# Silu by Tanh in the second layer's gated network, gate and up of a tile in one pair of banks

## The chip, the cores and the metric

The kernel runs on one core of a Trainium2 chip. Its engines are named as in the profile: PE (TensorE matmuls), PEld (its weight loads), DVE (VectorE), ACT (ScalarE), POOL (GpSimd), SP (SyncE, which issues DMAs). The metric is the device time of one execution in microseconds, as the median over runs; smaller is better.

## The reference

Two layers over 16 batches of 512 rows of 128 features. Each layer is a layer norm, attention with 16 heads of 8 features, a residual, a second norm and a feed-forward part. The first layer's attention is causal and its feed-forward part routes each row to 2 of 8 experts. The change is in the second layer's feed-forward part:

```
gate = fp4_linear(x, w_gate)        # 128 -> 352
y = fp4_linear(x, w_up)             # 128 -> 352
h = silu(gate) * y
return fp4_linear(h, w_down)        # 352 -> 128
```

`fp4_linear` rounds both operands to a 4-bit grid, with one scale per block of 16 along the last dimension: the block's largest absolute value divided by 6.

## The kernel before

Three programs run one after the other: `layer_zero`, `experts` and `layer_one`. In each, every engine has its own instruction stream with waits on semaphores; an engine works strictly in the order of its stream.

`layer_one` runs through *slots*, one for each quad: a quad is four heads of one tile of 128 rows, and a batch has 16 quads, so slot s of batch b is s = 16 b + offset. Tables (`MIDDLE`, `END`, `ACT_WORK`, `DVE_WORK`, `POOL_WORK`, `SP_WORK`, L1402 to L1416) give each further piece of work the offset at which it is due, and `due` finds those of a slot; within a slot they are issued in the order of the table. F is 10. An offset of F+33 thus belongs to batch b while the quads are already those of batch b+2.

In each slot PE computes the scores for the row maxima into two pairs of PSUM banks (L1688), the scores for the exponentials of the quad ten slots earlier into a ring of three banks (L1699), and the product with the values (L1711). DVE takes the maxima with two reductions (L1925), each of which frees a pair; ACT computes four exponentials (L1834). The pairs form a ring of two (`s`), the three banks another (`t`): a new use of a bank waits until its last use was read. Further uses of `s` are the transposed outputs ("out", L1744) and the up projections; of `t` among others the gate projections.

The feed-forward part of a batch, by offset: its input is quantised (`xlargest` F+25, with L136 and the divisor L142; `xquotient` F+26, L148 and L153; and so on to `xq`), transposed (`xqT` F+32), and at F+33 come four gate matmuls (L1758, one tile of 128 rows each, into `t` banks), two pairs of up matmuls (L1765, two tiles in a pair of banks), four Silus on ACT (L1863, bank to `h`), and on DVE for each two tiles the product `h` times up (L1946) and the block maxima (L136). Then `hinverse` F+34 (L142, L148), `hquotient` F+35 (L153), `hsizes` F+36 (ACT L158), `hraised` F+37 (L170), `hlowered` F+38 (L176), and on POOL `hscales` F+34 (L182) and `hq` F+39 (L186). Transposes follow at F+44, `down` at F+45 and F+53, the residual `add_down` at F+55 (L1627).

POOL also has, in the same order of slots, `split_max`, `factors4` (L1600 to L1613) at F+23 of the next batch, which is F+39 here, the slot of `hq`, `normalise` (L1553, L1556), `add_x` (L1590), and the gathers of expert rows (L1511) at offsets -30, -29, -27 and -26 of a batch five ahead: the first two fall on F+40.

In `experts`, nine transposes of quantised weights are copied from PSUM into `w_in_T` and `w_down_T` on DVE (L1378).

Of the kernel before, what the change touches and what calls it, by code (L numbers as in the profile page):

```python
# [1202 lines left out]
def experts(nc, m, psum, dram, NB):  # L1203
# [9 lines left out]
    with ExitStack() as ctx:  # L1213
# [117 lines left out]
        def _(dve):  # L1331
# [35 lines left out]
            for j in range(-2, NJ):  # L1367
# [5 lines left out]
                if j >= 0:  # L1373
                    e = dve.value_load(m["tile_expert"][0:1, j:j + 1], min_val=0, max_val=NE - 1)
                    dve.wait_ge(y_mm, j + 1)
                    if turn_of(j) is not None:
                        _, _, cols, rows_, dst = turns[turn_of(j)]
                        nc.vector.tensor_copy(dst, y_bank[j % 2][0:cols, TILE:TILE + rows_])  # L1378
                    if j >= LANES:
                        dve.wait_ge(stored[j % LANES], 16 * (j // LANES))  # L1380
                    nc.vector.tensor_tensor(y[j % LANES][:, :, :], y_bank[j % 2][:, 0:TILE].rearrange("p (s e) -> p s e", s=SUB),  # L1381
                                            m["b2"][:, e, :].unsqueeze(1).broadcast_to([P, SUB, E]), ALU.add).then_inc(y_ready, 1)
                    if 0 <= j - FIRST_PART < PARTS4 * len(weights4):
                        quantise_weights(*divmod(j - FIRST_PART, PARTS4))
                    if 0 <= j - FIRST_STACK < 4:
                        upper_constants(j - FIRST_STACK)


def layer_one(nc, m, psum, dram, NB, out):
# [10 lines left out]
    RING = {"xnT": "t", "qk": "t", "v": "t", "rowmax": "t", "out": "s",  # L1400
            "xqT": "t", "gate": "t", "up": "s", "turn": "t", "down": "t"}
    MIDDLE = [("rowmax", g, 4 * g + 6) for g in range(G)] + [  # L1402
        ("xnT", 0, -15), ("xqT", 0, F + 32)] + [("turn", k, F + 44) for k in range(NC)]
    END = [("out", g, F + 4 * g + 6) for g in range(G)] + [("v", 0, 0), ("qk", 0, -9), ("qk", 1, -8)] + [("gate", t, F + 33) for t in range(2)] + [("up", 0, F + 33)] + [
        ("gate", t, F + 33) for t in range(2, TT)] + [("up", 1, F + 33), ("down", 0, F + 45), ("down", 1, F + 53)]
    ACT_WORK = [("normalise4", 0, F + 24), ("xsizes", 0, F + 27), ("hsizes", 0, F + 36)]
    DVE_WORK = [("stats", 0, -20), ("stats4", 0, F + 22), ("xlargest", 0, F + 25), ("xquotient", 0, F + 26),
                ("xraised", 0, F + 28), ("xlowered", 0, F + 29), ("hinverse", 0, F + 34), ("hquotient", 0, F + 35),
                ("hraised", 0, F + 37), ("hlowered", 0, F + 38)]
    POOL_WORK = [("split_max", g, 4 * g + 5) for g in range(G)]  # L1410
    POOL_WORK += [("gather", k, -30 + (0, 1, 3, 4)[k // 2]) for k in range(2 * TT)]
    POOL_WORK += [("combine", 0, -22), ("combine", 1, -21), ("factors", 0, -19), ("normalise", 0, -17),
                  ("split", 0, -8), ("split", 1, -7), ("add_x", 0, F + 21), ("factors4", 0, F + 23),
                  ("xscales", 0, F + 26), ("xq", 0, F + 30), ("hscales", 0, F + 34), ("hq", 0, F + 39), ("add_down", 0, F + 55)]
    SP_WORK = [("max_out", g, 4 * g + 7) for g in range(G)] + [("parts", 0, -6), ("parts", 1, -5)]
# [6 lines left out]
    with ExitStack() as ctx:  # L1422
# [30 lines left out]
        x_step, x_scaled, x_sized, x_rounded, x_quant = sem("x_step"), sem("x_scaled"), sem("x_sized"), sem("x_rounded"), sem("x_quant")  # L1453
        h_step, h_scaled, h_sized, h_rounded, h_quant = sem("h_step"), sem("h_scaled"), sem("h_sized"), sem("h_rounded"), sem("h_quant")
        added, stored = sem("added"), [sem("stored0"), sem("stored1")]
        xw = Quantiser(nc, {"scales": x_scales, "quotient": xq, "rounder": xn4}, x_step, P, S // BLOCK)
# [207 lines left out]
        def _(pe):  # L1664
# [88 lines left out]

            def gate(b, t):
                if t == 0:
                    pe.wait_ge(t_read, at[("xqT", b, 0)] + 1)
                bank = t_bank(("gate", b, t))
                nc.tensor.matmul(bank[:, 0:HID], xqT[:, t * P:(t + 1) * P], m["w_in_T"][:, 0, :],  # L1758
                                 start=True, stop=True).then_inc(t_mm, 1)

            def up(b, k):
                pair = s_pair(("up", b, k))
                for i in range(2):
                    t = 2 * k + i
                    last = nc.tensor.matmul(pair[:, i * S:i * S + HID], xqT[:, t * P:(t + 1) * P], m["w_in_T"][:, 1, :],  # L1765
                                            start=True, stop=True)
                last.then_inc(s_mm, 1)

# [20 lines left out]
            for s in slots:  # L1789
# [19 lines left out]
                for kind, b, k in due(END, s):  # L1809
# [4 lines left out]
                    if kind == "v":  # L1814
                        values(b)
                    if kind == "gate":
                        gate(b, k)
                    if kind == "up":
                        up(b, k)
                    if kind == "down":  # L1820
# [3 lines left out]
        def _(act):  # L1824
# [11 lines left out]
            def read(kind, b, k):  # L1836
# [19 lines left out]
                if kind == "xqT":  # L1856
                    if b >= 1:
                        act.wait_ge(s_mm, at[("up", b - 1, 1)] + 1)
                    nc.scalar.copy(xqT[:, :], bank[:, :]).then_inc(t_read, 1)
                if kind == "gate":  # L1860
                    if b >= 1:
                        act.wait_ge(h_rounded, b)
                    nc.scalar.activation(h[:, k * HID:(k + 1) * HID], bank[:, 0:HID], ACT.Silu).then_inc(t_read, 1)  # L1863
                if kind == "turn":
# [4 lines left out]
                if kind == "down":  # L1869
                    if b >= 2:  # L1870
                        act.wait_ge(stored[b % 2], 16 * (b // 2))
                    nc.scalar.copy(result[:, b % 2, k * S // 2:(k + 1) * S // 2], bank[:, 0:S // 2]).then_inc(t_read, 1)

            def take_out(b, g):
# [15 lines left out]
            for s in slots:  # L1890
# [9 lines left out]
                for kind, b, k in due(END, s):  # L1900
                    if RING[kind] == "t":
                        read(kind, b, k)
                for kind, b, k in due(ACT_WORK, s):
                    if kind == "normalise4":
# [7 lines left out]
        def _(dve):  # L1912
# [14 lines left out]
            def read(kind, b, k):  # L1927
                bank = written((kind, b, k))
                if kind == "out":
# [7 lines left out]
                    if k == 0 and b >= 2:  # L1937
# [3 lines left out]
                                            ALU.mult).then_inc(s_read, 1)  # L1941
                if kind == "up":
                    tiles = h[:, 2 * k * HID:2 * (k + 1) * HID]
                    each = tiles.rearrange("p (t n) -> p t n", t=2)
                    dve.wait_ge(t_read, at[("gate", b, 2 * k + 1)] + 1)
                    nc.vector.tensor_tensor(each, each, bank[:, :].rearrange("p (t n) -> p t n", t=2)[:, :, 0:HID],  # L1946
                                            ALU.mult).then_inc(s_read, 1)
                    dve.wait_ge(s_read, at[("up", b, k)] + 1)
                    if k == 0 and b >= 1:
                        dve.wait_ge(h_scaled, b)  # L1950
                    last = hw.largest(tiles, k, 2)
                    if k == 1:
                        last.then_inc(h_step, 1)

# [131 lines left out]
```

## Time and profile before

| | |
|---|---|
| median of 3 runs | 2278.84 us (2276.51 to 2287.93) |
| profiled execution | 2285.23 us, its span 2283.2 us |
| busy in the span | PE 1991.6 (87%), DVE 1596.6 (70%), ACT 1396.6 (61%), POOL 1070.1 (47%) us |
| mean granted TensorE clock | 0.944 of full speed |
| second layer | from about 1130 us to the end |

A timeline row has: start in us, duration in us, engine, line, operation, output and inputs, how many instructions are merged into it, and in brackets the idle time before it with what ended it. "x2" rows merge instructions that follow without a gap. Rows of groups end in busy us, mean ns of one, idle us before and releaser. Each profile is one execution, so its numbers stand against its own time.

### The profile page before, as it was taken

To read this page: it belongs to the slowest core of one execution; us is meant where nothing else is said; L and a number is where in the kernel's file an instruction comes from. 1 tells how busy PE (TensorE), PEld (TensorE's weight loads), DVE (VectorE), ACT (ScalarE), POOL (GpSimd) and SP (SyncE) were. 2 spreads that over 40 slices of the span, in tenths; PEclk is the share of its full clock that TensorE was granted. 3 is DMA by queue.
4 is the path that set the end of the run, shared out by engine and by line. 5 is a ranking of instruction groups with operands and counts; after the bars stand their busy time and mean duration, and the time that the engine had idled before them with its cause. 6 is when DMAs were issued, how large, how long until landed. Compare 5 with 4: busy or idle time off the path is not lost.

```text
span 2283.2 us, 45224 instructions
## 1 busy us (share of the span) xinstructions
PE 1991.6 (87%) x13603; PEld 996.7 (44%) x13603; DVE 1596.6 (70%) x4211; ACT 1396.6 (61%) x3097; POOL 1070.1 (47%) x1770
## 2 busy tenths in 40 slices
PE   4999999999999839999728889999999999899984
PEld 1455555545554429989612223333333333333333
DVE  7888888878877533332136788888888878778844
ACT  0566666667666714444305677777777777777772
POOL 6334744647445240000174565666665655654222
PEclk6999999999999969999858999999999999999997
DMA  3242322223222025444322222222222212211100
GB/s 98 83 137 74 103 78 86 85 81 95 80 78 86 21 79 146 140 134 144 96 63 70 65 61 59 62 68 61 62 64 64 61 58 67 62 56 56 49 6 14
DMA packets 167648, 174.15 MB, mean 76 GB/s; under 512 B 42544, under 2 KB 126192, under 8 KB 167280
## 3 DMA queue, kind: packets, MB, share of 16 engines
q1 hardware_dynamic: 156944, 152.30, 22.5%
q0 software_dynamic: 8192, 16.79, 2.7%
q10 hardware_dynamic: 2272, 2.17, 0.4%
q8 instruction: 112, 1.84, 0.4%
q14 instruction: 128, 1.05, 0.2%
HBM read 120.30 MB, written 49.28 MB: 74 GB/s over the span
## 4 chain that ended last, share of the span: by engine, by line
PE 23%; DVE 15%; issue 5%; SPq 3%; ACT 2%; POOL 2%; DMA 1%; ACTq 0%; DVEq 0%; POOLq 0%
DVE l_rowmax L1925 8%; PE bank L1711 6%; PE bank L1699 5%; PE pair L1688 3%; PE bank L1785 2%; SPq L78 2%; PE bank L1758 2%; PE pair L1765 2%; DVE l_hq L153 2%; PE bank L1725 1%; DVE l_stats L1961 1%; DVE l_hq L176 1%; PE bank L1775 1%; POOL l_chosen_rows L1511 1%; SPq L98 1%
## 5 line engine op out<-in xcount | busy, mean ns | idle before, releaser
L1925 DVE TENSOR_REDUCE l_rowmax<-pair 128x2 f32<-128x1024 f32 x512 | 597.0, 1216 | 146.5 <-PE pair L1688 146.5
L1834 ACT ACTIVATE l_probs<-bank 128x512 f32<-128x512 f32 x1024 | 554.1, 602 | 95.1 <-PE bank L1699 87.8
L967 DVE CUSTOM_DVE_ANT_0 pair<-pair,mask_rows_q 128x512 f32<-128x512 f32 (+3 forms) x1024 | 476.5, 518 | 91.0 <-PE pair L687 84.0
L851 ACT ACTIVATE l_probs<-bank 128x256 f32<-128x256 f32 (+3 forms) x769 | 307.6, 444 | 110.4 <-PE bank L701 106.7
L1699 PE MATMUL bank<-q_stack,k_stack 128*128 128x512 bf16 x1024 | 320.5, 389 | 26.1 <-DMA q_stack<-l_rowmaxT 13.6
L687 PE MATMUL pair<-k_stack,q_stack 96*128 96x512 bf16 (+3 forms) x1024 | 317.9, 315 | 24.6 <-DVE l_rowmax L967 13.5
L1711 PE MATMUL bank<-l_probs,v_aug 128*32 128x512 f32 x2048 | 277.0, 613 | 2.6 <-ACT l_oT L1879 2.6
L1688 PE MATMUL pair<-k_stack,q_stack 64*128 64x512 bf16 x1024 | 177.9, 394 | 92.3 <-DVE l_rowmax L1925 62.4
L699 PE MATMUL bank<-q_stack,k_stack 128*128 128x256 bf16 (+3 forms) x769 | 233.1, 308 | 0.2
L713 PE MATMUL bank<-l_probs,v_aug 128*32 128x512 f32 (+3 forms) x2048 | 192.5, 448 | 20.0 <-ACT l_probs L851 17.5
L1699 PEld LDWEIGHTS bank<-q_stack,k_stack 128*128 128x128 bf16 x1024 | 75.0, 98 | 253.3 <-ACT l_probs L1834 135.4
L701 PE MATMUL bank<-mask_rows_k,ident_bf 128*128 128x128 bf16 x769 | 167.4, 221 | 0.0
L687 PEld LDWEIGHTS pair<-k_stack,q_stack 96*128 96x128 bf16 x1024 | 100.8, 99 | 117.3 <-DVE l_rowmax L967 48.1
L1688 PEld LDWEIGHTS pair<-k_stack,q_stack 64*128 64x128 bf16 x1024 | 39.5, 94 | 241.7 <-DVE l_rowmax L1925 136.2
L1511 POOL DMA_INDIRECT l_chosen_rows<-rows_out,l_slot_now x128 | 126.1, 985 | 40.0 <-issue 28.4
L967 DVE DVE_READ_ACCUMULATOR2_ANT l_rowmax<- 128x1 f32 x1024 | 144.1, 141 | 0.0
L616 POOL DMA_INDIRECT rows_in<-l_xn,l_slot x128 | 127.8, 999 | 31.3 <-issue 28.9
L1381 DVE TENSOR_TENSOR experts_y<-bank,b 128x256 f32<-128x256 f32 x72 | 30.4, 423 | 159.8 <-PE bank L1305 159.8
L1305 PEld LDWEIGHTS bank<-w,experts_hT 128*128 128x128 f32 x1152 | 139.1, 192 | 3.9
L1305 PE MATMUL bank<-w,experts_hT 128*128 x1152 | 140.1, 275 | 0.0
L1509 POOL COPY l_slot_now<-slots 128x8 int32<-128x8 int32 x16 | 2.9, 184 | 291.6 <-POOLq L1213 291.6
L851 ACT ACTIVATE l_probs<-pair 128x384 f32<-128x384 f32 (+3 forms) x255 | 113.0, 443 | 39.2 <-PE pair L701 36.3
(290 smaller groups left out, 3386.0 us busy)
## 6 DMA issues: line engine op xcount, KB each, us to landing
q_stack<-scratch SPq DMA_DIRECT2D x192, 96.0 KB
experts_w<-in_w SPq DMA_DIRECT2D x72, 256.0 KB, 2.5
k_stack<-scratch SPq DMA_DIRECT2D x180, 96.0 KB
q_stack<-scratch SPq DMA_DIRECT2D x320, 48.0 KB
k_stack<-scratch SPq DMA_DIRECT2D x320, 48.0 KB
scratch<-l_q_parts SPq DMA_DIRECT2D x32, 384.0 KB, 2.5
scratch<-l_k_parts SPq DMA_DIRECT2D x31, 384.0 KB, 2.6
experts_rows<-rows_in SPq DMA_DIRECT2D x72, 128.0 KB, 2.2
```

The source lines that it names most:

```text
L687: nc.tensor.matmul(bank[:, 0:keys(t)], q_stack[b % 2][0:MAXROW, h_, t * P:(t + 1) * P], k_stack[b % 2][0:MAXROW, h_, 0:keys(t)], start=Tru ...
L699: nc.tensor.matmul(bank[:, first(t):S], k_stack[b % 2][:, h_, t * P:(t + 1) * P], q_stack[b % 2][:, h_, first(t):S], start=True, stop=False)
L701: nc.tensor.matmul(bank[:, first(t):first(t) + P], ident_bf[:, :], m["mask_rows_k"][:, :], start=False, stop=True).then_inc(t_mm, 1)
L713: last = nc.tensor.matmul(pv_bank[j * VW:(j + 1) * VW, first(t):S], v_aug[b % 2][:, t, g * HG + j, :], probs[:, (a * HG + j) % PSLOTS, fir ...
L851: nc.scalar.activation(probs[:, (a * HG + j) % PSLOTS, c0:S], bank[:, c0:S], ACT.Exp, scale=SCALE).then_inc(t_read, 1)
L967: nc.vector.tensor_tensor_reduce(scores, scores, m["mask_rows_q"][:, S - keys(t):S], 1.0, LOWEST, ALU.add, ALU.max, rowmax[:, g % 2, c:c + ...
L1305: last = nc.tensor.matmul(y_bank[j % 2][:, s * E:(s + 1) * E], hT[j % 2][:, c, s * P:(s + 1) * P], m["w2"][:, e, c, :], start=c == 0, stop ...
L1688: last = nc.tensor.matmul(banks[:, half * S:(half + 1) * S], q_stack[b % 2][rows, h_, t * P:(t + 1) * P], k_stack[b % 2][rows, h_, :], sta ...
L1699: nc.tensor.matmul(bank[:, :], k_stack[b % 2][:, h_, t * P:(t + 1) * P], q_stack[b % 2][:, h_, :], start=True, stop=True).then_inc(t_mm, 1)
L1711: last = nc.tensor.matmul(pv_bank[j * VW:(j + 1) * VW, :], v_aug[b % 2][:, t, g * HG + j, :], probs[:, (a * HG + j) % PSLOTS, :], start=t ...
L1834: nc.scalar.activation(probs[:, (a * HG + j) % PSLOTS, :], bank[:, :], ACT.Exp, scale=SCALE).then_inc(t_read, 1)
L1925: nc.vector.tensor_reduce(largest, banks[:, :].rearrange("p (k n) -> p k n", k=2), X_AXIS, ALU.max).then_inc(s_read, 1)
```

## The change

In the second layer, silu(g) is computed as g/2 times (1 + tanh(g/2)). The factor one half is put into the turned up weights in `experts`, where the copy from PSUM becomes a multiplication by 0.5 or 1.0. Gate and up of one tile go into the two banks of one pair of the `s` ring, two tiles at F+33 and two at F+34. ACT computes Tanh with scale 0.5 from the gate's bank to `h`; DVE computes (tanh + 1) times gate and then times up, for each tile, and the block maxima for each two tiles. All quantising steps of `h` after it come one slot later; the transposes and `down` keep their offsets. The ring `t` loses four uses per batch, the ring `s` has four where it had two.

```diff
-                        _, _, cols, rows_, dst = turns[turn_of(j)]
-                        nc.vector.tensor_copy(dst, y_bank[j % 2][0:cols, TILE:TILE + rows_])
+                        slot_, _, cols, rows_, dst = turns[turn_of(j)]
+                        half_up = 0.5 if len(CHUNKS) <= slot_ < 2 * len(CHUNKS) else 1.0
+                        nc.vector.tensor_scalar(dst, y_bank[j % 2][0:cols, TILE:TILE + rows_], half_up, None, ALU.mult)
...
-            "xqT": "t", "gate": "t", "up": "s", "turn": "t", "down": "t"}
+            "xqT": "t", "gateup": "s", "turn": "t", "down": "t"}
...
-    END = [("out", g, F + 4 * g + 6) for g in range(G)] + [("v", 0, 0), ("qk", 0, -9), ("qk", 1, -8)] + [("gate", t, F + 33) for t in range(2)] + [("up", 0, F + 33)] + [
-        ("gate", t, F + 33) for t in range(2, TT)] + [("up", 1, F + 33), ("down", 0, F + 45), ("down", 1, F + 53)]
-    ACT_WORK = [("normalise4", 0, F + 24), ("xsizes", 0, F + 27), ("hsizes", 0, F + 36)]
+    END = [("out", g, F + 4 * g + 6) for g in range(G)] + [("v", 0, 0), ("qk", 0, -9), ("qk", 1, -8)] + [
+        ("gateup", t, F + 33 + t // 2) for t in range(TT)] + [("down", 0, F + 45), ("down", 1, F + 53)]
+    ACT_WORK = [("normalise4", 0, F + 24), ("xsizes", 0, F + 27), ("hsizes", 0, F + 37)]
...
-                ("xraised", 0, F + 28), ("xlowered", 0, F + 29), ("hinverse", 0, F + 34), ("hquotient", 0, F + 35),
-                ("hraised", 0, F + 37), ("hlowered", 0, F + 38)]
+                ("xraised", 0, F + 28), ("xlowered", 0, F + 29), ("hinverse", 0, F + 35), ("hquotient", 0, F + 36),
+                ("hraised", 0, F + 38), ("hlowered", 0, F + 39)]
...
-                  ("xscales", 0, F + 26), ("xq", 0, F + 30), ("hscales", 0, F + 34), ("hq", 0, F + 39), ("add_down", 0, F + 55)]
+                  ("xscales", 0, F + 26), ("xq", 0, F + 30), ("hscales", 0, F + 35), ("hq", 0, F + 40), ("add_down", 0, F + 55)]
...
-            def gate(b, t):
+            def gate_and_up(b, t):
                 if t == 0:
                     pe.wait_ge(t_read, at[("xqT", b, 0)] + 1)
-                bank = t_bank(("gate", b, t))
-                nc.tensor.matmul(bank[:, 0:HID], xqT[:, t * P:(t + 1) * P], m["w_in_T"][:, 0, :],
-                                 start=True, stop=True).then_inc(t_mm, 1)
-
-            def up(b, k):
-                pair = s_pair(("up", b, k))
+                pair = s_pair(("gateup", b, t))
                 for i in range(2):
-                    t = 2 * k + i
-                    last = nc.tensor.matmul(pair[:, i * S:i * S + HID], xqT[:, t * P:(t + 1) * P], m["w_in_T"][:, 1, :],
+                    last = nc.tensor.matmul(pair[:, i * S:i * S + HID], xqT[:, t * P:(t + 1) * P], m["w_in_T"][:, i, :],
                                             start=True, stop=True)
+                    if i == 0:
+                        last.then_inc(gate_mm, 1)
                 last.then_inc(s_mm, 1)
...
-                if kind == "gate":
-                    if b >= 1:
-                        act.wait_ge(h_rounded, b)
-                    nc.scalar.activation(h[:, k * HID:(k + 1) * HID], bank[:, 0:HID], ACT.Silu).then_inc(t_read, 1)
...
+            def tanh_of_half(b, t):
+                act.wait_ge(gate_mm, TT * b + t + 1)
+                gate = s_pairs[at[("gateup", b, t)] % S_PAIRS][:, 0:HID]
+                if b >= 1:
+                    act.wait_ge(h_rounded, b)
+                nc.scalar.activation(h[:, t * HID:(t + 1) * HID], gate, ACT.Tanh, scale=0.5).then_inc(tanh_done, 1)
...
-                if kind == "up":
-                    tiles = h[:, 2 * k * HID:2 * (k + 1) * HID]
-                    each = tiles.rearrange("p (t n) -> p t n", t=2)
-                    dve.wait_ge(t_read, at[("gate", b, 2 * k + 1)] + 1)
-                    nc.vector.tensor_tensor(each, each, bank[:, :].rearrange("p (t n) -> p t n", t=2)[:, :, 0:HID],
-                                            ALU.mult).then_inc(s_read, 1)
...
+                if kind == "gateup":
+                    tile = h[:, k * HID:(k + 1) * HID]
+                    dve.wait_ge(tanh_done, TT * b + k + 1)
+                    nc.vector.scalar_tensor_tensor(tile, tile, 1.0, bank[:, 0:HID], ALU.add, ALU.mult).then_inc(gated, 1)
+                    dve.wait_ge(gated, TT * b + k + 1)
+                    nc.vector.tensor_tensor(tile, tile, bank[:, S:S + HID], ALU.mult).then_inc(s_read, 1)
+                    if k % 2:
+                        dve.wait_ge(s_read, at[("gateup", b, k)] + 1)
+                        if k == 1 and b >= 1:
+                            dve.wait_ge(h_scaled, b)
+                        last = hw.largest(h[:, (k - 1) * HID:(k + 1) * HID], k // 2, 2)
+                        if k == TT - 1:
+                            last.then_inc(h_step, 1)
```

## Rows read from the trace of the kernel before

**Rows 1.** The page's part 4: the chain that ended last, by engine and by line.

```profile
PE 23%; DVE 15%; issue 5%; SPq 3%; ACT 2%; POOL 2%; DMA 1%; ACTq 0%; DVEq 0%; POOLq 0%
DVE l_rowmax L1925 8%; PE bank L1711 6%; PE bank L1699 5%; PE pair L1688 3%; PE bank L1785 2%; SPq L78 2%; PE bank L1758 2%; PE pair L1765 2%; DVE l_hq L153 2%; PE bank L1725 1%; DVE l_stats L1961 1%; DVE l_hq L176 1%; PE bank L1775 1%; POOL l_chosen_rows L1511 1%; SPq L98 1%
```

**Rows 2.** Windows: stretch, length, busy us (PE, PEld, DVE, ACT, POOL), clock, DMA, GB/s.

```profile
1717.50:1782.00 64.50, 58.83 (x348) 20.84 (x348) 53.74 (x72) 48.82 (x95) 40.52 (x59) 1.00 0.22 63
1846.00:1912.00 66.00, 60.32 (x348) 21.75 (x348) 53.61 (x72) 48.70 (x95) 40.49 (x59) 0.97 0.21 62
...
2110.20:2171.20 61.00, 56.78 (x345) 19.88 (x341) 51.95 (x64) 47.22 (x92) 15.23 (x30) 1.00 0.17 51
```

**Rows 3.** Groups of ACT: Silu and its table load, busy us, mean ns.

```profile
L1863 ACT ACTIVATE l_h<-bank 128x352 f32<-128x352 f32 x64 | 28.0, 462 | 16.1 <-PE bank L1758 13.8
...
L1863 ACT ACT_TABLE_LOAD x15 | 19.2, 1283 | 0.3
```

**Rows 4.** Timeline of DVE from F+33 to F+42 of one batch.

```profile
1715.73 2.36 DVE L1925 TENSOR_REDUCE l_rowmax<-pair 128x2 f32<-128x1024 f32 x2 [0.90 <-PE pair L1688]
1720.07 0.89 DVE L1946 TENSOR_TENSOR l_h<-l_h,pair 128x704 f32<-128x704 f32 x1 [1.99 <-PE pair L1765]
...
1722.43 0.89 DVE L1946 TENSOR_TENSOR l_h<-l_h,pair 128x704 f32<-128x704 f32 x1 [0.56 <-PE pair L1765]
...
1740.16 2.36 DVE L1925 TENSOR_REDUCE l_rowmax<-pair 128x2 f32<-128x1024 f32 x2 [0.52 <-PE pair L1688]
...
1744.19 1.59 DVE L176 SCALAR_TENSOR_TENSOR l_hq<-l_h,l_hq 128x1408 f32<-128x1408 f32 x1
1745.70 4.61 DVE L1925 TENSOR_REDUCE l_rowmax<-pair 128x2 f32<-128x1024 f32 x4
1751.10 2.36 DVE L1925 TENSOR_REDUCE l_rowmax<-pair 128x2 f32<-128x1024 f32 x2 [0.79 <-PE pair L1688]
1753.37 0.68 DVE L136 TENSOR_REDUCE l_x_scales<-l_xn 128x32 f32<-128x512 f32 x1
1754.08 0.18 DVE L142 TENSOR_SCALAR l_x_scales<-l_x_scales 128x32 f32<-128x32 f32 x1
1754.69 2.36 DVE L1925 TENSOR_REDUCE l_rowmax<-pair 128x2 f32<-128x1024 f32 x2 [0.44 <-PE pair L1688]
```

**Rows 5.** Timeline of PE in the same batch, at F+33 and F+44.

```profile
1717.40 1.45 PE L1758 MATMUL bank<-w_in_T,l_xqT 128*128 128x352 f32 x4
...
1760.99 0.39 PE L1688 MATMUL pair<-k_stack,q_stack 64*128 64x512 bf16 x2 [0.54 <-DVE l_rowmax L1925]
```

**Rows 6.** Groups of DVE by form, in the expert stage.

```profile
L176 DVE SCALAR_TENSOR_TENSOR experts_fp_quotient<-experts_fp_rounder,experts_fp_quotient 128x352 f32<-128x352 f32 x1 | 0.5, 525 | 0.0
...
L1378 DVE COPY w_in_T<-bank 128x128 f32<-128x128 f32 x4 | 1.2, 292 | 11.7 <-PE bank L1305 11.7
```

**Rows 7.** Line L153 (min/median/max ns), then timelines of DVE and POOL at 218 us.

```profile
L153 DVE TENSOR_TENSOR l_hq<-l_h,l_h_scales x16: 1615/2451/2458, 1343.8 to 2263.1; 128x1408 f32<-128x1408 f32 x16
...
218.89 0.42 DVE L1111 TENSOR_SCALAR l_total<-l_ratio 128x8 f32<-128x8 f32 x1
...
218.66 0.62 POOL L567 TENSOR_SCALAR l_q_parts<-l_q_f 128x512 bf16<-128x512 f32 x1 [10.03 <-ACT l_q_f L865]
```

**Rows 8.** Timeline of POOL in the same batch, from F+38 on.

```profile
1744.36 1.47 POOL L1600 TENSOR_SCALAR l_rstd<-l_mean_var 128x4 f32<-128x4 f32 x1 [3.80 <-DVE l_mean_var L1965]
...
1748.29 0.23 POOL L1613 TENSOR_SCALAR l_rstd<-l_rstd 128x4 f32<-128x4 f32 x1
1748.49 2.59 POOL L186 TENSOR_TENSOR l_hq<-l_hq,l_h_scales 128x1408 f32<-128x1408 f32 x1
1751.04 1.26 POOL L1627 TENSOR_TENSOR l_result<-l_result,x_res 128x512 f32<-128x512 f32 x1
...
1754.13 0.95 POOL L1511 DMA_INDIRECT l_chosen_rows<-rows_out,l_slot_now  x1 [0.30 <-DVE l_x_scales L136]
```

**Rows 9.** Chain of work in order of time: start, us, what.

```profile
2195.97 1.49 POOL l_rstd L1600
```

More of the change, by code:

```diff
@@ L1454, in layer_one @@
         h_step, h_scaled, h_sized, h_rounded, h_quant = sem("h_step"), sem("h_scaled"), sem("h_sized"), sem("h_rounded"), sem("h_quant")
+        gate_mm, tanh_done, gated = sem("gate_mm"), sem("tanh_done"), sem("gated")
         added, stored = sem("added"), [sem("stored0"), sem("stored1")]
@@ L1815, in _ @@
                         values(b)
-                    if kind == "gate":
-                        gate(b, k)
-                    if kind == "up":
-                        up(b, k)
+                    if kind == "gateup":
+                        gate_and_up(b, k)
                     if kind == "down":
@@ L1857, in read @@
                     if b >= 1:
-                        act.wait_ge(s_mm, at[("up", b - 1, 1)] + 1)
+                        act.wait_ge(s_mm, at[("gateup", b - 1, TT - 1)] + 1)
                     nc.scalar.copy(xqT[:, :], bank[:, :]).then_inc(t_read, 1)
-                if kind == "gate":
-                    if b >= 1:
-                        act.wait_ge(h_rounded, b)
-                    nc.scalar.activation(h[:, k * HID:(k + 1) * HID], bank[:, 0:HID], ACT.Silu).then_inc(t_read, 1)
                 if kind == "turn":
@@ L1902, in _ @@
                         read(kind, b, k)
+                    if kind == "gateup":
+                        tanh_of_half(b, k)
                 for kind, b, k in due(ACT_WORK, s):
@@ L1941, in read @@
                                             ALU.mult).then_inc(s_read, 1)
-                if kind == "up":
-                    tiles = h[:, 2 * k * HID:2 * (k + 1) * HID]
-                    each = tiles.rearrange("p (t n) -> p t n", t=2)
-                    dve.wait_ge(t_read, at[("gate", b, 2 * k + 1)] + 1)
-                    nc.vector.tensor_tensor(each, each, bank[:, :].rearrange("p (t n) -> p t n", t=2)[:, :, 0:HID],
-                                            ALU.mult).then_inc(s_read, 1)
[L1948 to L1953, printed above, removed]
+                if kind == "gateup":
+                    tile = h[:, k * HID:(k + 1) * HID]
[10 more added lines that the diff above has]
+                            last.then_inc(h_step, 1)
             def statistics(b, done, ready, into, mean_var_, factors_used):
```

## The prediction

> **What bounds the kernel now.** All engines are partly busy in every stage, so shares of busy time do not say what bounds it. I read the page's chain of work first: time on it is PE 23% and DVE 15%, ACT only 2%, and neither of ACT's table loads is among its lines [rows 1]. Next, the stretches of one batch each: a batch of the second layer takes 64.5 us in its steady state, with PE busy 58.8, DVE 53.7 and ACT 48.8 [rows 2]. So ACT has 16 us to spare per batch, and PE and DVE must take turns. Then ACT's groups: Silu costs 462 ns a tile, and each Silu group is preceded by a table load of 1283 ns, 15 of them, with 15 more at the exp line (30 in all, 29 beside the first) [rows 3].
>
> Where PE and DVE take turns is in the DVE timeline. I follow the batch whose gate/up quad (offset F+33) starts on DVE at 1715.73, and look at the idle time and who ends it [rows 4]. DVE waits 1.99 us and 0.56 us for the up projections, then works nearly without a gap for eight quads, with short waits for PE of 0.52, 0.79 and 0.44 us at F+38, F+41 and F+42. In that stretch PE waits for DVE, as before 1760.99 [rows 5]; from F+45 on PE leads again. All of it, 1718.09 (1715.73 + 2.36) to 1754.69, is 36.60 us, with 4.30 us idle. In the same place ACT's loads delay nothing that DVE was not late for anyway.
>
> **The change part by part.**
> Table loads. Of 29 loads after the first, all go if Tanh needs no switch: 29 x 1.283 = 37.2 us of ACT. They lie beside PE's gate/up matmuls and DVE's product and block maxima, so I cost them at nothing; if that cover were absent the gain would be up to 37.2 us (a rival below). No row shows a Tanh. The Trainium skill, "ScalarE: Activation LUTs" (Table sets: the hidden batching unit), puts tanh into exp's set, so that the two need one load; no run here shows it yet. The same page (What ACT_TABLE_LOAD costs) prices a switch at about 2.66 us with its drain, an estimate of 77 us for 29, where the row has 1.283 each; as the loads are not on the chain, the sum would be the same by either. Tanh on 352 columns with an immediate scale is taken at Silu's 462 ns.
>
> DVE arithmetic. A batch loses two products of 704 columns, 0.89 us each [rows 4], and gains eight operations of 352 columns (four scalar-tensor-tensor, four tensor-tensor). The form on 352 columns exists once elsewhere: 525 ns [rows 6]; its inputs lie in SBUF, those of the product in PSUM, at 0.89 for 704, so between 0.44 and 0.53 each; I take 0.52. That is 8 x 0.52 - 2 x 0.89 = +2.4 us per batch. The block maxima stay (two of 704).
>
> The two quads. PE now does four matmul groups at F+33 and four at F+34. Two such groups have their result 1.45 us after the start at 1717.40 [rows 5], so DVE can start tile 0 at 1718.9: 0.8 us idle in place of 1.99 + 0.56. But at F+34 tile 2 needs the bank pair that the second reduction of that quad has just left: PE starts only then, 1.45 us to the result, with DVE doing the "out" step meanwhile; new idle between 0 and 1.5, I take 1.1. ACT's queue behind a waiting Tanh holds exps whose matmuls stand behind the same gates on PE, so this wait costs nothing more.
>
> The later steps. `hinverse`, `hquotient`, `hsizes`, `hraised`, `hlowered`, `hscales` and `hq` come one quad later. `hquotient` (L153) costs 2.45 us in the median and 1.61 at least [rows 7]; it starts while POOL is in a tensor-tensor, and the excess of 0.84 is what was left of POOL's. One quad later it meets the end of another; loss 0 to 1.3, I take 0.3. `hraised` leaves F+37, so the wait of 0.52 there stays; `hlowered` (1.59) leaves F+38 and lands behind F+39, where it fills the waits of 0.79 and 0.44. Sum for DVE from 1718.09 to the start of F+42: 36.60 - 4.30 idle - 0.84 + 2.4 + 0.8 + 1.1 + 0.5 + 0.3 = 36.6. The swap is even, from -1 to +1.2 us per batch. `hscales` on POOL now stands behind `split_max` and `factors` of F+35; it is wanted only at F+40. No DMA issue of SP is moved.
>
> What is not even is POOL's queue. `hq` (L186, 2.59 us) was ahead of `add_down` and the gathers; now it is behind `add_down` and the first two gathers. Let T be the end of the DVE operation at F+38 (before, `hlowered`: 1744.19 + 1.59 = 1745.78; after, `hraised`, equally long). POOL's L1600 is held until T (1744.36 + 1.47 = 1745.83), and its last step L1613 ends at 1748.52, T + 2.74 [rows 8]. In the new order `hlowered` starts on DVE after F+39's two reductions, at T + 2.2, and lasts to T + 3.8; POOL's last small steps (L1613 from 1748.29, T + 2.5) are held for it and end at T + 4.2. `add_down` to the end of the second gather takes 4.04 us (1751.04 to 1755.08) [rows 8]. So `hq` runs on POOL from T + 8.2 to T + 10.8.
>
> On DVE, four reductions (4.61), `hlowered` (1.59), two more (2.36) and the block maximum of x (0.68) [rows 4] end at T + 9.0, less small overlaps. The next operation, the divisor of x (L142, a tensor-scalar on SBUF), normally takes 0.2 us. What happens to such an operation when POOL is in an arithmetic instruction is shown in the first layer: L1111, a tensor-scalar of 8 columns, started at 218.89, took 0.42 us and ended at 219.31 with POOL's L567 (218.66 + 0.62) [rows 7]. So L142 will be held until `hq` ends, 10.8 - 9.0 = 1.8 us, and F+42's reductions stand behind it on DVE, and PE's next scores behind them. Bounds: if `hlowered` does not hold POOL, `hq` ends at T + 9.4 and the wait is 0.4; if gathers come late it is 0; it is at most 2.6. I take 1.75, as the rows give the order of these instructions. PE has no slack there to absorb it (it waits for DVE at 1760.99).
>
> The Trainium skill states the rule behind this in "GPSIMD Engine Reference" (1. Specifications): POOL's SBUF interface is shared with VectorE, and contends with DVE instructions in a two-port mode or with two SBUF inputs. Both rows agree with it (L153 and L1111), and it speaks against this change.
>
> How many batches. Gathers in that place belong to the batch five further on, so they exist for batches 0 to 10, eleven of sixteen; in the last batches POOL's busy time falls to 15.2 us [rows 2]. There `hq` follows `add_down` at once, ends at T + 8.0, and holds nothing. 11 x 1.75 = +19 us; the other two steady batches 0.
>
> Tail. With no more reductions between them, `hraised` and `hlowered` stand back to back behind the statistics, and POOL's `factors4` (L1600, on the chain at 2195.97 with 1.49 us [rows 9]) is held for a second one: +1.6 for batch 13, about +0.6 for 14 (the table load gone there gives back the rest). The last batch pays 2.4 us of DVE less the 0.56 and about 1.0 that tile-wise work saves: +0.8. Together +3, from 0 to 4.5.
>
> First part. Nine copies from PSUM in the expert stage become multiplications by a constant at 292 ns for 128 columns [rows 6], with DVE waiting 11.7 us for PE there: 0.
>
> Sum: 19 + 3 = +22 us. Against the profiled execution, 2285.23 us (span 2283.2 and 2.0 around it), 2307; this execution was 6.4 us above the median of the runs, 2278.84, so the same shift gives 2301, and I write 2300.
>
> **The rivals.**
> 1. The collision misses (the case on the other side). Place: L142 at F+41. It decides at the order of times T + 9.0 against `hq`'s T + 8.2 to T + 10.8: if DVE comes 0.8 us earlier or POOL 1.8 us earlier or 2 us later, L142 goes through. For it: the margin is under 1 us of hand-made schedule. Then the swap is even, tail +2: 2281, no change.
> 2. Loads on the path. If exps of F+34 did set the pace, 14 batches would gain a load of 1.28 or more: -18 to -37, say 2258. For: PE has waits for ACT. Against: the chain has 2% ACT [rows 1].
> 3. The change doesn't do what it says: Tanh needs its own load. Then two switches per quad pair, four loads per batch in place of two. Only the first delays DVE, by about 0.6 us: 13 x 0.6 = +8 on top of the forecast, 2308.
> 4. A lower clock. One batch with a mean granted clock of 0.97 of the full 2.4 GHz took 66.0 us against 64.5 at 1.00 [rows 2]. If the longer stop of PE at F+42 brings this into most of the eleven batches, 11 x 1.5 = +16: 2316.
>
> **How the numbers follow.** Forecast 0.48, rival 1 0.25, rival 2 0.12, rival 3 0.05, rival 4 0.10. The bound of what can be told from no change is 0.5%, 11.4 us: 2267 to 2290. Faster is rival 2: 0.12. Same is rival 1 with the forecast's low edge (wait of 0.4): 0.27. Slower is the rest: 0.61. The forecast's own range, with waits from 1.2 to 2.1 us and the even swap's uncertainty, is 2291 to 2309. For 8 in 10 the low end goes to 2276, under rival 1, and the high end to 2317, above rivals 3 and 4; outside are rival 2 and the edges.
>
> **What would show it.** Right: L142 of x with durations near 2 us in eleven batches, ending with POOL's L186; batch period 66 to 66.5 us; ACT about 2.4 us less busy per batch; DVE about 2.4 more; one load in the second layer. Wrong: L142 still at 0.2 us (rival 1), a period under 64 us (rival 2), loads at Tanh (rival 3), more slices under full clock (rival 4). My forecast also fails if the idle at F+34 is well above 1.1 us, or if L153 in its new place loses more than 1 us.

## The result, and the profile after

The changed kernel takes 2324.39 us (median of 8 runs, 2313.1 to 2327.78); the kernel before took 2280.74 beside it. The ratio is 1.0184, 95% interval 1.0165 to 1.0203: 43.6 us slower, where 2300 was forecast, with a range of 2276 to 2317. The profiled execution has 2326.69 us, span 2325.0, mean granted clock 0.939.

The page of the changed kernel, busy times and the chain that ended last; the lines of the chain answer to [rows 1]:

```profile
PE 2009.1 (86%) x13603; PEld 997.4 (43%) x13603; DVE 1646.7 (71%) x4307; ACT 1360.5 (59%) x3068; POOL 1073.4 (46%) x1770
...
PE 25%; DVE 15%; issue 5%; POOL 3%; ACT 2%; SPq 2%; DMA 0%; ACTq 0%; DVEq 0%; POOLq 0%
```

ACT is 36 us less busy, DVE 50 us more, and the chain has ACT at 2% as before. Groups of ACT (busy us, mean ns; idle us before and its releaser), against [rows 3]:

```profile
L1871 ACT ACTIVATE l_h<-pair 128x352 f32<-128x352 f32 x64 | 29.7, 464 | 66.6 <-PE pair L1761 66.6
...
L1830 ACT ACT_TABLE_LOAD x1 | 1.3, 1283 | 0.0
```

Tanh costs what Silu did (464 against 462 ns) and 29 of the 30 loads are gone. The Trainium skill, "ScalarE: Activation LUTs" (Table sets: the hidden batching unit), has tanh in exp's set; by that rule no load stands between them, and the trace agrees.

Windows of three batches (length, busy us of PE, PEld, DVE, ACT, POOL, clock, DMA, GB/s), against [rows 2]:

```profile
1666.20:1733.60 67.40, 59.62 (x353) 21.04 (x349) 57.29 (x78) 46.48 (x93) 40.76 (x60) 1.00 0.21 60
1802.00:1870.50 68.50, 60.97 (x353) 20.91 (x349) 57.22 (x78) 46.57 (x93) 41.35 (x60) 0.98 0.20 59
2142.40:2205.10 62.70, 57.15 (x345) 19.87 (x341) 54.14 (x70) 44.90 (x90) 15.20 (x30) 1.00 0.17 50
```

A batch takes 67.4 us at full clock, not 64.5. DVE is busy 3.5 us more in it; but 1.6 of that is one instruction of 32 columns. The DVE timeline of the first of these batches shows it, against [rows 4]:

```profile
1667.69 0.52 DVE L1946 SCALAR_TENSOR_TENSOR l_h<-l_h,pair 128x352 f32<-128x352 f32 x1 [0.80 <-PE pair L1761]
1668.24 0.52 DVE L1948 TENSOR_TENSOR l_h<-l_h,pair 128x352 f32<-128x352 f32 x1
...
1674.67 0.52 DVE L1946 SCALAR_TENSOR_TENSOR l_h<-l_h,pair 128x352 f32<-128x352 f32 x1 [1.05 <-PE pair L1761]
...
1684.26 1.92 DVE L153 TENSOR_TENSOR l_hq<-l_h,l_h_scales 128x1408 f32<-128x1408 f32 x1
...
1688.66 2.36 DVE L1926 TENSOR_REDUCE l_rowmax<-pair 128x2 f32<-128x1024 f32 x2 [0.21 <-PE pair L1690]
1692.10 0.26 DVE L1936 RECIPROCAL l_recip<-pair 128x16 f32<-128x16 f32 x1 [1.08 <-PE pair L1746]
...
1703.76 0.67 DVE L136 TENSOR_REDUCE l_x_scales<-l_xn 128x32 f32<-128x512 f32 x1
1704.47 1.80 DVE L142 TENSOR_SCALAR l_x_scales<-l_x_scales 128x32 f32<-128x32 f32 x1
```

The idle of 0.80 and 1.05 us at tiles 0 and 2 and the products at 0.52 are as forecast. L142, the divisor of x, takes 1.80 us where it took 0.18. And there is a wait of 1.08 us for the transposed outputs (slot F+38) that the forecast does not have. POOL in the same batch, against [rows 8]:

```profile
1697.90 1.48 POOL L1614 TENSOR_TENSOR l_rstd<-l_rstd,l_mean_var 128x4 f32<-128x4 f32 x1
1699.34 0.23 POOL L1615 TENSOR_SCALAR l_rstd<-l_rstd 128x4 f32<-128x4 f32 x1
1699.54 1.26 POOL L1629 TENSOR_TENSOR l_result<-l_result,x_res 128x512 f32<-128x512 f32 x1
...
1703.62 2.60 POOL L186 TENSOR_TENSOR l_hq<-l_hq,l_h_scales 128x1408 f32<-128x1408 f32 x1
```

`hq` ends at 1706.22, L142 at 1706.27. With T = 1695.52, the end of `hraised`, `hq` runs from T + 8.1 to T + 10.7 and L142 starts at T + 8.95; the forecast had 8.2, 10.8 and 9.0. PE then waits for the reductions behind L142 (timeline of PE):

```profile
1707.55 0.63 PE L1746 MATMUL pair<-ident,l_oT 128*128 128x128 f32 x4 [1.37 <-DVE l_rowmax L1926]
```

The other wait begins on ACT, in the slot F+37 (timeline of ACT):

```profile
1687.89 0.37 ACT L1864 COPY l_result<-bank 128x256 f32<-128x256 f32 x1 [1.55 <-PE bank L1783]
1688.16 1.38 ACT L158 ACTIVATE l_h<-l_hq 128x1408 f32<-128x1408 f32 x1
1689.44 2.05 ACT L1830 ACTIVATE l_probs<-bank 128x512 f32<-128x512 f32 x4
```

and reaches PE (timeline of PE):

```profile
1690.09 0.39 PE L1701 MATMUL bank<-q_stack,k_stack 128*128 128x512 bf16 x1 [0.88 <-ACT l_probs L1830]
```

`hsizes` (L158), one quad later, now stands behind the copy of `down`, for which ACT first waits 1.55 us; the exps of F+38 stand behind both, and PE waits 0.88 us for a bank of the ring. In the kernel before, `hsizes` was done a slot earlier and the exps stood directly behind the copy (timeline of ACT):

```profile
1733.62 1.38 ACT L158 ACTIVATE l_h<-l_hq 128x1408 f32<-128x1408 f32 x1 [0.34 <-DVE l_hq L153]
...
1739.40 0.37 ACT L1872 COPY l_result<-bank 128x256 f32<-128x256 f32 x1 [1.66 <-PE bank L1785]
1739.67 2.11 ACT L1834 ACTIVATE l_probs<-bank 128x512 f32<-128x512 f32 x4
```

Last, the clock. Two windows of the changed kernel, one ahead of a stretch at half clock (1.2 GHz) and one in it:

```profile
1461.00:1477.00 16.00, 13.04 (x65) 4.96 (x68) 13.62 (x28) 7.83 (x17) 4.52 (x13) 1.00 0.25 81
1477.00:1480.00 3.00, 3.00 (x13) 0.40 (x14) 3.00 (x3) 1.46 (x4) 2.84 (x4) 0.50 0.33 98
```

PE was busy 13.04 of the 16 us before the clock fell. Just before it fell, PE waited 0.76 and 0.74 us for DVE's reductions (ahead of 1474.78 and 1475.91); the batch shown above has the same two waits (ahead of 1680.21 and 1681.35) and kept the full clock. Eight batches of the changed kernel have such a stretch, 3.4 us long, near F+36; the kernel before has two near F+37 (both have one more near F+44, at 1985 and 1958). With one, a batch of the changed kernel takes 68.5 us, not 67.3.

### The profile page after: what moved, and what is told of

It is laid out like the page before. It is cut to its first block, busy times and chain, and to the rows that moved or that the text cites. A ratio compares the mean times of both kernels' runs of the same rounds, so it can differ in the third digit from the quotient of the medians.

```text
span 2325.0 us, 45323 instructions
## 1 busy us (share of the span) xinstructions
PE 2009.1 (86%) x13603; PEld 997.4 (43%) x13603; DVE 1646.7 (71%) x4307; ACT 1360.5 (59%) x3068; POOL 1073.4 (46%) x1770
## 4 chain that ended last, share of the span: by engine, by line
PE 25%; DVE 15%; issue 5%; POOL 3%; ACT 2%; SPq 2%; DMA 0%; ACTq 0%; DVEq 0%; POOLq 0%
DVE l_rowmax L1926 8%; PE bank L1713 7%; PE bank L1701 6%; PE pair L1761 3%; PE pair L1690 3%; PE bank L1783 2%; SPq L78 1%; PE bank L1727 1%; DVE l_stats L1963 1%; ACT l_probs L1830 1%; PE pair L1746 1%; DVE l_hq L176 1%; DVE l_hq L170 1%; POOL l_chosen_rows L1513 1%; DVE l_h L1946 1%
## 5 line engine op out<-in xcount | busy, mean ns | idle before, releaser
L1701 PE MATMUL bank<-q_stack,k_stack 128*128 128x512 bf16 x1024 | 325.3, 394 | 31.1 <-ACT l_probs L1830 17.8
L1713 PE MATMUL bank<-l_probs,v_aug 128*32 128x512 f32 x2048 | 282.7, 625 | 0.2 <-ACT l_oT L1878 0.2
```

The source lines that it names most:

```text
L1701: nc.tensor.matmul(bank[:, :], k_stack[b % 2][:, h_, t * P:(t + 1) * P], q_stack[b % 2][:, h_, :], start=True, stop=True).then_inc(t_mm, 1)
L1713: last = nc.tensor.matmul(pv_bank[j * VW:(j + 1) * VW, :], v_aug[b % 2][:, t, g * HG + j, :], probs[:, (a * HG + j) % PSLOTS, :], start=t ...
```

## The experiments

For each kernel I took, on DVE, the end of the row-maximum reductions of each slot, and the time from slot to slot, as the median over those of ten batches that ran at full clock throughout (three to nine of them). What a kernel gains or loses on the kernel before then stands in a slot. Cumulated from the end of the reductions of F+33 (us per batch, + is later than before; the column F+35, for example, adds what DVE does behind the reductions of F+34 and the reductions of F+35):

```
                      F+34   F+35   F+36   F+37   F+38   F+39   F+40   F+41   F+42   F+43
after                -2.18   1.26  -0.32   1.52  -0.32   0.93   2.47   1.58   2.66   2.66
e1_hq_first          -2.18   1.26  -0.32   1.52  -0.32   0.79   2.33   1.44   0.91   0.84
e2_sizes_back        -2.18   2.07   1.25   1.25   1.25   1.25   2.78   1.90   2.97   2.96
e3_offsets_back      -2.18   2.07   1.24   1.24   1.23   1.24   1.23   1.23   1.24   1.24
e4_before_late        0.00  -0.79  -2.38  -0.53  -2.37  -1.26   0.27  -0.61   0.47   0.46
e5_late_hq            0.00  -0.79  -2.38  -0.54  -2.38  -1.27   0.26  -0.62  -1.15  -1.22
e6_late_hq_sizes      0.00  -0.79  -2.38  -0.54  -2.38  -2.31  -0.78  -1.66  -2.20  -2.27
e7_after_hq_sizes    -2.18   1.27  -0.32   1.51  -0.32  -0.27   1.27   0.38  -0.15  -0.22
e8_before_tanh        0.00   0.00   0.00   0.00   0.00   0.00   0.00   0.00   0.00   0.00
e9_no_gate_product   -2.73   0.16  -1.43   0.40  -1.43  -1.37   0.16  -0.72  -1.25  -1.32
e10_one_quad          0.71  -0.08  -1.67   0.17  -1.66  -1.61  -0.07  -0.96  -1.49  -1.56
```

From F+43 to the next F+33 no kernel differs from before by more than 0.01 us. Stretches at half clock near F+36 or F+37, in the profiled executions: 2 before, 8 after, then e1 5, e2 9, e3 6, e4 to e6 none, e7 4, e8 3, e9 6, e10 none.

**e1: `hq` ahead of the gathers.** On the changed kernel:

```diff
+    POOL_WORK += [("hq", 0, F + 40)]
     POOL_WORK += [("gather", k, -30 + (0, 1, 3, 4)[k // 2]) for k in range(2 * TT)]
...
-                  ... ("hscales", 0, F + 35), ("hq", 0, F + 40), ("add_down", 0, F + 55)]
+                  ... ("hscales", 0, F + 35), ("add_down", 0, F + 55)]
```

> The changed kernel with one thing moved: in the slot F+40 POOL's hq stands ahead of the gathers, not behind them. Theory A (the prediction's step: hq on POOL holds the divisor of x, L142, for 1.8 us in eleven batches, and PE has no slack to take it up): hq then ends at about T + 8, before L142 comes at T + 9.0; L142 falls from 1.8 us to about 0.2, and 11 x 1.76 = 19 us go, from 2324 to about 2305, with gate periods shorter by 1.8 us in batches 0 to 10. Rival B (the wait at L142 only takes the place of another one that would come in any case, for example PE's or that of the exps): L142 falls too, but the time moves by less than 8 us, 2316 to 2324.

2304.39 us, ratio to before 1.0108 (1.009 to 1.0127): 20 us back, theory A. The divisor of x by line (min/median/max ns), first in the changed kernel:

```profile
L142 DVE TENSOR_SCALAR l_x_scales<-l_x_scales x16: 181/1793/1800, 1303.6 to 2283.8; 128x32 f32<-128x32 f32 x16
```

and in e1, where most are at 0.39 us:

```profile
L142 DVE TENSOR_SCALAR l_x_scales<-l_x_scales x16: 180/389/1378, 1300.5 to 2261.0; 128x32 f32<-128x32 f32 x16
```

The table puts the gain where it should be: up to F+41 the two kernels are within 0.14 us, and in the step to F+42 the changed kernel loses 1.08 and e1 gains 0.53, 1.6 us apart. The hold came in nine batches (1.79 to 1.80) and a small one in a tenth (0.56), so it carries some 15 us; of the other 5, three half-clock stretches less, at 1.15 us, are 3.5, and the steps to F+39 and F+43, 0.14 and 0.07 us a batch better in e1, are about 2.

**e2: the first half of the moves undone.** On the changed kernel, `hinverse` F+34, `hquotient` F+35, `hscales` F+34, `hsizes` F+36; the rest one quad late.

> The changed kernel with hinverse, hquotient, hscales and hsizes back at the offsets of before (F+34, F+35, F+34, F+36); hraised, hlowered and hq stay one quad late. Theory A (hsizes on ACT at F+37, 1.38 us, is issued behind the copy of the down projection and delays the exps of F+38, so that PE waits 0.9 us for ACT in each of some 13 batches): 13 x 0.9 = 12 us go, 2324 to about 2312, and L142 still takes 1.8 us. Rival C (that wait is only a small part, and what is left beside the 19 us of L142 is the cost of the second quad's bank pair and of the eight products): 2320 to 2326, no change that can be measured.

2325.8 us, 1.0199 (1.0179 to 1.0218): no gain, as rival C has it. But the table shows that it changed two things at once. The wait at F+38 is gone (level from F+38 to F+39, where the changed kernel loses 1.25); what was lost in its place lies ahead, up to F+38, where the late `hquotient` and `hinverse` had gained 1.57. The run did not isolate `hsizes`; e6 and e7 do.

**e3: all steps of h at the offsets of before,** so that only Tanh, the products and the bank pairs are left of the change.

> The changed kernel with all steps of h (hinverse, hquotient, hsizes, hraised, hlowered, hscales, hq) at the offsets of before: what is left of the change is Tanh, the products on DVE and the bank pairs over two quads. Theory A (the moves cost about 31 us in waits, the rest of the change is even to within 1 us per batch, and the half clock in some batches goes with the waits): 2281 to 2295, L142 at 0.2 us. Rival C (the bank pairs and the products are what costs): 2305 to 2325.

2301.56 us, 1.0087 (1.0062 to 1.0113): between the theories. With the old offsets the new form of the product costs 1.24 us a batch: it gains 2.18 in F+33, from where half of the work went to F+34, and loses 4.25 there, 2.07 in all; the step to F+36 gives 0.83 back, where L153 takes 1.62 us in the median in place of 2.45. The 2.07 agrees with the 2.05 of e7 against e6 below. Half-clock stretches in six batches add 0.5 us each.

**e4: the moves alone,** on the kernel before:

```diff
-    ACT_WORK = [... ("hsizes", 0, F + 36)]
+    ACT_WORK = [... ("hsizes", 0, F + 37)]
...
-                ... ("hinverse", 0, F + 34), ("hquotient", 0, F + 35),
-                ("hraised", 0, F + 37), ("hlowered", 0, F + 38)]
+                ... ("hinverse", 0, F + 35), ("hquotient", 0, F + 36),
+                ("hraised", 0, F + 38), ("hlowered", 0, F + 39)]
...
-                  ... ("hscales", 0, F + 34), ("hq", 0, F + 39), ("add_down", 0, F + 55)]
+                  ... ("hscales", 0, F + 35), ("hq", 0, F + 40), ("add_down", 0, F + 55)]
```

> The kernel before (Silu, gate and up as they were) with only the steps of h moved one quad later, as the change has them. Theory A (the moves alone carry the loss: L142 held in eleven batches, +19, and the exps of F+38 behind hsizes, +12): 2305 to 2318, L142 near 1.8 us. Rival C (the moves are harmless without the new products and banks): 2276 to 2290.

2283.92 us, 1.0011 (0.9997 to 1.0024): no slower, theory A fails as it was put. Yet the hold is there:

```profile
L142 DVE TENSOR_SCALAR l_x_scales<-l_x_scales x16: 180/1796/1803, 1296.6 to 2237.1; 128x32 f32<-128x32 f32 x16
```

By the table the moved kernel is 2.37 us ahead at F+38, where 1.6 us of steps are still to come that the kernel before has done. It loses 1.11 at the wait (to F+39), 0.65 from there to F+41, where the late `hlowered` is made up in part by waits that it fills, and 1.08 at the hold (to F+42). Either the hold was harmless, or gains and losses cancelled. The next two runs decide.

**e5: e4 with `hq` ahead of the gathers** (the edit of e1).

> The kernel before with the steps of h one quad later, and hq ahead of the gathers in F+40. Theory D (the moves are three terms that happened to cancel: hquotient and its neighbours leave POOL's tensor-tensor, about -2.4 us a batch by F+35 in the trace of the moved kernel; the exps of F+38 stand behind hsizes, about +0.9; L142 is held, +1.6 to 1.8): without the hold 11 x 1.7 = 19 us go from 2284, to about 2265, faster than before. Rival E (the hold of L142 was harmless there, as the moved kernel was not slower, and its time would have gone to a wait for PE): 2280 to 2287.

2269.15 us, 0.9948 (0.9932 to 0.9963): theory D. Gains and losses of the moves had cancelled; without the hold they gain.

**e6: e5 with `hsizes` ahead of the copy of `down`** on ACT:

```diff
+                for kind, b, k in due(ACT_WORK, s):
+                    if kind == "hsizes":
+                        hw.sizes(act, QUANT_STEPS * b, h_sized)
                 for kind, b, k in due(END, s):
                     if RING[kind] == "t":
                         read(kind, b, k)
                 for kind, b, k in due(ACT_WORK, s):
...
-                    if kind == "hsizes":
-                        hw.sizes(act, QUANT_STEPS * b, h_sized)
```

> As the kernel before with late steps and hq ahead of the gathers, and hsizes on ACT ahead of the copy of the down projection in its slot F+37, where ACT otherwise sits idle 1.5 us for PE. Theory D: the exps of F+38 come 1.4 us earlier, DVE's wait of 1.08 us for the transposed outputs at F+37 falls to about 0.2 or less, 13 x 0.9 = 12 us go: about 2253. Rival F (that wait is PE's own, by its work of F+37, and not ACT's): no change against the kernel without this edit, 2260 to 2270.

2256.99 us, 0.9892 (0.987 to 0.9915): 12 us on e5, theory D, and the fastest version, faster than both kernels. ACT in e6, slot F+37:

```profile
1719.00 1.40 ACT L158 ACTIVATE l_h<-l_hq 128x1408 f32<-128x1408 f32 x1
1720.69 0.37 ACT L1873 COPY l_result<-bank 128x256 f32<-128x256 f32 x1 [0.29 <-PE bank L1786]
1720.96 2.16 ACT L1835 ACTIVATE l_probs<-bank 128x512 f32<-128x512 f32 x4
```

and DVE in the same place, with no wait ahead of the outputs:

```profile
1721.45 2.36 DVE L1927 TENSOR_REDUCE l_rowmax<-pair 128x2 f32<-128x1024 f32 x2 [0.22 <-PE pair L1689]
1723.84 0.26 DVE L1937 RECIPROCAL l_recip<-pair 128x16 f32<-128x16 f32 x1
```

The 1.4 us of `hsizes` now lie in the time in which ACT waited for `down`. What is left is the gain of the late steps alone, 2.27 us a batch: from the reductions of F+33 to those of F+43 DVE is idle 3.2 us in a batch of middle length, where it was 4.7, and L153 takes 1.92 us in place of 2.45; the rest was not traced.

**e7: the changed kernel with both edits.**

> The changed kernel with hq ahead of the gathers and hsizes ahead of the copy of the down projection. Theory D: 12 us go from 2304, to about 2293; what is left over the kernel before is the eight products and the second quad's bank pair (1.75 us a batch in the kernel with the offsets of before) less what the later steps give back. Rival F: 2301 to 2307, as without this edit.

2290.76 us, 1.0045 (1.0025 to 1.0065): 13.6 us on e1, theory D again. A batch at full clock is now 0.22 us shorter than before. The 10 us that are still lost lie elsewhere: in the profiled executions 3.4 in batches with a half-clock stretch in either kernel, 1.9 in batch 13 and 3.9 behind the last gates.

**e8: Tanh for Silu in the kernel before, nothing else.**

> The kernel before with Tanh of half the gate in place of Silu and nothing else, so that the product with the gate is left out and no instruction is added: the table loads of the second layer go, and nothing else changes. Theory A (the loads lie beside PE's matmuls and DVE's work): 2277 to 2285. Rival 2 of the prediction (the loads set the pace of the exps): 14 to 28 loads of 1.28 us, 2245 to 2263.

2283.09 us, 1.0003 (0.9987 to 1.0019), with one load at the exp line as in the changed kernel, and every slot as before to 0.01 us. In the kernel before, the loads of the second layer are worth nothing.

**e9: e7 without the scalar-tensor-tensor** (products with the gate left out):

```diff
-                    nc.vector.scalar_tensor_tensor(tile, tile, 1.0, bank[:, 0:HID], ALU.add, ALU.mult).then_inc(gated, 1)
-                    dve.wait_ge(gated, TT * b + k + 1)
```

> The changed kernel with hq ahead of the gathers and hsizes ahead of the copy, and without the scalar-tensor-tensor with the gate on DVE: the four products (tanh + 1) times gate of a batch are left out. Theory G (what the new form of the gated product costs, about 2.1 us a batch over the kernel with Silu and the same order of steps, is DVE's time at F+33 and F+34, where PE waits for DVE): 4 x 0.55 = 2.2 us go in each batch, 14 x 2.2 = 31 us, from 2291 to about 2260. Rival H (PE's matmuls into the bank pairs set the pace there, and DVE would only wait longer): 2280 to 2291.

2274.97 us, 0.9967 (0.9947 to 0.9986): 16 us on e7, half of what theory G has. DVE in F+33 of e9:

```profile
1712.61 0.52 DVE L1948 TENSOR_TENSOR l_h<-l_h,pair 128x352 f32<-128x352 f32 x1 [0.80 <-PE pair L1762]
1713.80 0.52 DVE L1948 TENSOR_TENSOR l_h<-l_h,pair 128x352 f32<-128x352 f32 x1 [0.66 <-PE pair L1762]
```

PE has a tile ready every 1.2 us (1712.61 to 1713.80). Of the two products left out in a pair of tiles only one counts; in place of the other DVE waits 0.66 us for PE's second tile. By the table the gain on e7 is 1.10 us a batch, 2 x 0.55. Theory and rival each had half.

**e10: e7 with all four tiles in F+33.**

```diff
-        ("gateup", t, F + 33 + t // 2) for t in range(TT)] + [...
+        ("gateup", t, F + 33) for t in range(TT)] + [...
```

> The changed kernel with hq ahead of the gathers and hsizes ahead of the copy, and all four tiles of gate and up in the slot F+33, none in F+34. Theory G (the second quad costs DVE a wait of about 1.05 us for tile 2, whose bank pair is freed only by the reductions ahead of it; behind tile 0's products that pair comes free while DVE works on tile 1): 1.0 us a batch goes, 13 us, from 2291 to about 2278. Rival I (the wait only moves, to the reductions of F+34, whose matmuls then need the pairs of tiles 2 and 3): 2286 to 2295.

2267.81 us, 0.9927 (0.9899 to 0.9955): 23 us on e7, more than theory G has. DVE at the second pair of tiles:

```profile
1709.14 0.89 DVE L136 TENSOR_REDUCE l_h_scales<-l_h 128x44 f32<-128x704 f32 x1
1709.95 0.51 DVE L1948 SCALAR_TENSOR_TENSOR l_h<-l_h,pair 128x352 f32<-128x352 f32 x1
...
1712.03 0.89 DVE L136 TENSOR_REDUCE l_h_scales<-l_h 128x44 f32<-128x704 f32 x1
1712.84 2.35 DVE L1928 TENSOR_REDUCE l_rowmax<-pair 128x2 f32<-128x1024 f32 x2
```

The wait of 1.05 us is gone and does not come back at the reductions. A batch is 1.34 us shorter by the table, some 17 us in 13 batches; and the four half-clock stretches near F+36, about 1.3 us each in e7, are gone, some 5 us. With the steps of h in the same order, Tanh in one quad costs 0.7 us a batch over Silu (e10 against e6).

## Why the prediction was wrong in size

**Direction and main mechanism held.** L142 is held by `hq` at the times worked out (T + 8.95 and T + 10.7), and e1 and e5 show that the wait reaches the end. The rule that the prediction took from the Trainium skill, "GPSIMD Engine Reference" (1. Specifications), fits: L142 is an instruction of DVE on SBUF, POOL's L186 a tensor-tensor on SBUF, and they end 0.05 us apart; whether L142 ran in a two-port mode no trace shows. The size was a little off: nine full holds, not eleven, some 15 us against 19. And where the prediction has `hq` hold nothing, near the end, the last two L142 take 1.38 us too (one from 2239.65 to 2241.03, beside an L186 that ends at 2241.00); that this reaches the end is not shown.

**The step that failed: `hsizes` moved and costed at nothing.** The part on the later steps lists it among those that come one quad later and then prices `hquotient`, `hraised`, `hlowered`, `hscales` and `hq`; `hsizes` gets no price; of ACT as a whole the prediction says that it has 16 us to spare per batch. ACT had spare time, but not there: at F+37 its queue holds the copy of `down`, which waits for PE, and the exps of F+38 are behind. The price is 1.05 us a batch (e6 against e5, e7 against e1), 12 to 14 us. The rows that show the place, the copy of `down` with ACT's wait of 1.66 us and the exps behind it, were in the trace of before; the prediction does not use them.

**"The swap is even."** Without that wait and the hold it was: -0.22 us a batch in e7. The parts also came: 0.80 and 1.05 us idle (forecast 0.8 and 1.1), the products at 0.52, L153 at 1.92 in most batches (forecast 1.61 + 0.3). Even meant two opposite sums, though: the new product costs +2.05 (e7 against e6) and the late steps gain 2.27 (e6). The prediction had both in one sum and so did not see that the second can be had without the first.

**Table loads worth nothing:** right, shown by e8, where no instruction is added or moved.

**Rival 4, the lower clock,** had a chance of 0.10 and came in part, beside the forecast: eight batches with a stretch near F+36 in place of two. At 1.15 us each (68.5 against 67.3), less two of 1.6 in before (66.3 against 64.7), that is some 6 us. What brings them more often was not settled; the versions with tiles of the gated product in two quads have 4 to 9, those without at most 3. Rivals 1 to 3 did not come: L142 was held, no loads were on the path, Tanh needs none.

**Tail: +3 forecast, about +8 measured.** From the last gates to the end it is 31.9 us against 28.1. The product part was right: from the first gate matmul to L142 of h 7.59 us (2293.14 to 2300.73) against 6.88, +0.7, forecast +0.8. Not foreseen was that `add_down` of the batch before meets L153 on DVE, which takes 2.41 us against 1.63 in before, and that the last `down` runs at half clock. Windows of these 24 matmuls, in the changed kernel:

```profile
2315.10:2320.50 5.40, 5.25 (x24) 5.06 (x24) 0.00 (x0) 0.44 (x3) 0.00 (x0) 0.54 0.00 0
```

and in the kernel before:

```profile
2275.60:2281.00 5.40, 2.94 (x24) 2.75 (x24) 0.00 (x0) 0.81 (x3) 1.26 (x1) 1.00 0.00 0
```

That is 2.3 us, and it is not shown to be the change's: in e8, whose slots are those of before, the last `down` ran at half clock as well and took 5.49 us (from 2273.13). Batch 13, by the starts of its gates and of the next, lost 3.9 us where 1.6 was forecast.

**The sum.** In the two profiled executions the time from the first gates to the end grew by 43.8 us. Hold 15, `hsizes` 1.05 x 12 = 13 (the first batch has no `down` ahead of it and is 62.41 us in both e5 and e6), swap -0.22 x 13 = -3, clock 6, batches 13 and 14 and the tail 8: 39. Of the other 5 us some 2 went with the hold in e1, by the steps to F+39 and F+43 (the three terms make 2.44 of the 2.66 us in the table); the rest was not traced to a cause. Against the forecast of 22 the misses are thus `hsizes` +13, clock +6, tail +5, hold -4, swap -3 and the untraced 5. The hold and the swap hide a part of what was missed. What was not tried: holding the clock of the changed kernel fixed; its share is read from the batches with and without the stretch.

## What to carry to other kernels

When a step moves to another slot, list for every engine what it will now stand behind and what will stand behind it, for the cheap step on the idle engine too: 1.4 us of ACT behind a copy that waits for PE cost nearly as much as the hold that was found. A wait that one engine's order creates is often removed by the order alone: two reorderings within a slot gave back 33.6 us, and one quad in place of two another 23. And a change that measures as nothing (e4) can be a gain and a loss of the same size; a table of time by slot separates them, where the total cannot.

## What the runs showed of the hardware that was not expected

A tensor-scalar of 32 columns on DVE took 1.80 us in place of 0.18, as forecast, with POOL in a tensor-tensor on SBUF that ended with it. It also went the other way round: POOL's L1614 on 4 columns took 1.48 us instead of about 0.2 beside DVE's L176 (1697.70 + 1.61). Four maximum reductions, which read PSUM, ran at 1.15 us each (4.61 from 1699.24), the first two of them beside POOL's L1629 (1699.54 + 1.26), and L136, a reduction on SBUF, took its usual 0.67 us although L186 had begun ahead of it (1703.62 against 1703.76). The half clock came back at the same place of the batch: the changed kernel's stretches of 3.4 us begin at 1477.0, 1545.2 and 1613.5, and they cost e2 only 0.3 to 0.7 us each (68.0 to 68.3 us a batch, 67.6 to 67.8 without), where they cost the changed kernel 1.15.
